# Statistics of the residual moved to the last quarter of the MLP, the mixer's front rebuilt, dequantisation in halves

**Trace summary.** How to read it: one execution, slowest core, us unless ns; L and a number is a source line. 1 busy time by engine, 2 the same in 40 slices (tenths; PEclk the granted TensorE clock), 3 DMA queues, 4 the chain that set the end, 5 groups by cost and what they waited for, 6 DMA issues and landing times.

```text
span 1662.2 us, 20168 instructions
## 1 busy us (share of the span) xinstructions
PE 1486.9 (89%) x6397; PEld 710.3 (43%) x6524; DVE 1203.5 (72%) x1451; ACT 1158.9 (70%) x1617; POOL 751.5 (45%) x598
## 2 busy tenths in 40 slices
PE   3667786677599999999999999999999999999998
PEld 3333443334244444444444444444444444444443
DVE  4997897979979888988889898888889722112112
ACT  2766657556769797978788797979788744444443
POOL 4568666673435354352525354353525332222222
PEclk9888988889799999999999999999999999999999
DMA  3023211232124344443445344444444434443442
GB/s 115 1 95 120 95 71 52 92 120 89 63 88 167 147 181 165 183 165 146 184 162 186 140 183 148 173 175 165 171 160 176 158 139 165 171 152 146 167 174 101
DMA packets 59104, 230.56 MB, mean 139 GB/s; under 512 B 6192, under 2 KB 23088, under 8 KB 43184
## 3 DMA queue, kind: packets, MB, share of 16 engines
q1 hardware_dynamic: 40688, 212.12, 34.1%
q10 hardware_dynamic: 16320, 15.73, 3.0%
q0 software_dynamic: 2048, 2.10, 0.6%
HBM read 135.43 MB, written 94.50 MB: 138 GB/s over the span
## 4 chain that ended last, share of the span: by engine, by line
issue 36%; PE 31%; POOL 20%; DVE 9%; ACT 3%; DMA 1%; POOLq 0%; SPq 0%; DVEq 0%; ACTq 0%
POOL g_lo L648 10%; PE bank L859 4%; PE bank L858 4%; PE bank L862 4%; POOL w_q L432 3%; PE bank L848 2%; PE bank L847 2%; PE bank L846 2%; DVE q_dif L368 2%; POOL emb_next L549 2%; POOL w_scaled L417 2%; POOL w_clip L422 1%; PE bank L770 1%; PE bank L786 1%; DVE err L373 1%
## 5 line engine op out<-in xcount | busy, mean ns | idle before, releaser
L648 POOL TENSOR_TENSOR g_lo<-mix,g_hi 128x512 bf16<-128x512 f32 x256 | 344.2, 1345 | 734.4 <-ACT mix L1059 734.4
L368 DVE SCALAR_TENSOR_TENSOR q_dif<-q_left,w_norm 128x1024 f32<-128x1024 uint8 x256 | 383.7, 1503 | 8.9
L859 PE MATMUL bank<-pj_w,g_hi 128*128 128x512 bf16 x1024 | 388.1, 379 | 0.9
L858 PE MATMUL bank<-pj_w,g_hi 128*128 128x512 bf16 x1006 | 381.3, 379 | 0.6
L1053 ACT ACTIVATE mix<-bank,c_bias 128x512 f32<-128x512 f32 x256 | 175.1, 684 | 258.3 <-PE bank L848 253.4
L1284 DVE SCALAR_TENSOR_TENSOR res<-bank,res 128x512 f32<-128x512 f32 x256 | 174.4, 744 | 219.8 <-PE bank L862 219.4
L309 ACT ACTIVATE q_left<-w_norm,q_max 128x1024 uint8<-128x1024 f32 x256 | 290.3, 1142 | 54.6 <-DVE w_norm L360 51.3
L373 DVE TENSOR_REDUCE err<-q_dif 128x16 f32<-128x1024 f32 x256 | 308.2, 1209 | 7.1 <-ACT q_dif L314 7.1
L314 ACT ACTIVATE q_dif<-q_dif,neg_top 128x1024 f32<-128x1024 f32 x256 | 292.0, 1141 | 8.4 <-DVE q_dif L368 8.4
L862 PE MATMUL bank<-pj_w,g_lo 128*128 128x512 bf16 x983 | 287.4, 379 | 1.5
L1058 ACT ACTIVATE g_hi<-mix 128x512 bf16<-128x512 f32 x256 | 160.0, 625 | 3.8
(11 more groups left out here) (160 smaller groups left out, 2024.1 us busy)
## 6 DMA issues: line engine op xcount, KB each, us to landing
acc_dram<-res SPq DMA_DIRECT2D x62, 1026.0 KB, 5.3
res<-acc_dram SPq DMA_DIRECT2D x62, 1026.0 KB, 5.3
x_sb<-x_dram SPq DMA_DIRECT2D x62, 768.0 KB, 6.2
out<-res SPq DMA_DIRECT2D x16, 1024.0 KB, 4.3
x_dram<-x_sb SPq DMA_DIRECT2D x16, 768.0 KB, 4.4
w_next<-w_fc ACTq DMA_DIRECT2D x15, 256.0 KB, 3.7
w_next<-w_proj ACTq DMA_DIRECT2D x15, 256.0 KB, 4.3
w_raw<-w_fc ACTq DMA_DIRECT2D x15, 256.0 KB, 2.8
```

What stands on the lines that cost most here:

```text
L368: dve.scalar_tensor_tensor(out=q_dif[:, s % RING, :], in0=q_left[:, s % RING, :], scalar=SHRINKS[s], in1=w_norm[:], op0=ALU.mult, op1=ALU. ...
L648: pool.tensor_tensor(g_lo[:, j % GR, :], act_g[:, j % GR, :], g_hi[:, j % GR, :], ALU.subtract).then_inc(g_lo_ready, 1)
L858: pe.matmul(bank[O_BANK + k][:], ghi, w_h, start=(c == 0), stop=False)
L859: pe.matmul(bank[O_BANK + k][:], ghi, w_l, start=False, stop=False)
```

**Timings so far.**

| | before |
|---|---|
| measured, median of 3 | 1663.68 us (1662.66 to 1667.21) |
| the profiled execution | 1664.05 us, span 1662.2 us |
| TensorE (PE) busy | 1486.9 us, 89% |
| VectorE (DVE) busy | 1203.5 us, 72% |
| ScalarE (ACT) busy | 1158.9 us, 70% |
| GpSimd (POOL) busy | 751.5 us, 45% |
| mean DMA rate | 139 GB/s |

**Task.**

```python
def tok(x, weight):                      # x: 16 x 512 ids, weight: 8000 x 64
    embs = weight[x]
    return einsum('bsd,btd->bst', embs, embs) / sqrt(64)          # 16 x 512 x 512

def mixer(x, gamma, beta, W_in, b_in, W_out, b_out, W_skip, b_skip):
    u = layernorm(x) * gamma + beta
    delta, b_proj, c_proj = split(u @ W_in + b_in, 3)             # 3 x 128
    a, tc = sigmoid(delta), tanh(c_proj)
    h_t = (1 - a_t) * h_{t-1} + a_t * b_t ;  y_t = h_t * tc_t     # scan over 512 tokens
    return y @ W_out + b_out + x @ W_skip + b_skip

def ffn(x, w_fc, w_proj):                # w_fc 2048 x 512, w_proj 512 x 2048
    # each weight: blocks of 64, 16 candidate scales, keep the one of least squared error, int5
    z = relu(x @ quant(w_fc).T)
    return (z * z) @ quant(w_proj).T

h = tok(ids, weight)
h = h + mixer(layernorm(h), ...)
h = h + ffn(layernorm(h), w_fc, w_proj)                           # out: 16 x 512 x 512 f32
```

**Modification.**

- Residual: the mixer no longer takes bn_stats of res and stores no reciprocal beside it. It stores res to a tensor of its own (h_dram). The first MLP quarter copies its sums, the others add them unscaled, and in the last quarter each group loads the residual too (into the memory of q_dif), takes the statistics there, and forms sum x reciprocal + residual in a pass of its own (finish_group).
- Mixer: the embeddings are gathered straight into two buffers, so the copies are gone; both reciprocal roots come from one power on 128x16 in place of two on 128x8 in a chain of seven operations; y is multiplied on VectorE in place of GpSimd, and the high bf16 parts of lhs and y are made on GpSimd in place of VectorE. The gathers stand earlier in GpSimd's order, the projections later in TensorE's and ScalarE's, and one semaphore at the step's start becomes three.
- Dequantisation: multiply, subtract and add go by halves (w_fc, w_proj), each with its own transposes and splits; in the MLP the second half's transposes come one group later.
- Prologue: the constants are waited for in groups, and the bias work is put behind the first front.

```diff
-SELECT_AT, SCALE_AT, CLIP_AT, WEIGHTS_AT = 4, 5, 6, 10
+SELECT_AT, SCALE_AT, CLIP_AT, WEIGHTS_AT = 4, 5, 6, (10, 14)
...
-        ACC = KT * D + KT
+        ACC = KT * D
         x_dram = nc.dram_tensor("x_dram", [SEQS, P, XPARTS * TOK], BF16).ap()
         acc_dram = nc.dram_tensor("acc_dram", [SEQS, P, ACC], F32).ap()
+        h_dram = nc.dram_tensor("h_dram", [SEQS, P, ACC], F32).ap()
...
-        emb_next = sb("emb_next", [P, KT, 2, EMB])
-        emb3 = sb("emb3", [P, KT, 3, EMB])
+        emb3 = sb("emb3", [P, 2, KT, 3, EMB])
...
+        def w_slot(half, par, part, c):
+            return fc_slot(par, part, c) if half == 0 else pj_slot(par, part, c)
+
+        def w_bank(half, banks):
+            return tiled(bank[banks[0]][:]) if half == 0 else bank[banks[1]][:]
+
+        def act_weights(act, u, half, par, c, banks):
+
+            act.wait_ge(w_t_ps[half], u + 1)
+            act.activation(w_slot(half, par, 0, c), w_bank(half, banks), ACT.Copy).then_inc(w_hi_ready[half], 1)
...
+        def half_of(t, half):
+            return t[:, half * D:(half + 1) * D]
+
+        def pool_multiply(pool, u, half):
+
+            scale = qs[:, 6, half * (NB // 2):(half + 1) * (NB // 2)].unsqueeze(2).to_broadcast([P, NB // 2, QB])
             pool.wait_ge(clip_ready, u + 1)
-            pool.tensor_tensor(blocks(w_clip[:]), blocks(w_scaled[:]), per_block(qs[:, 6, :]), ALU.mult).then_inc(deq_step, 1)
-
-        def pool_change(pool, u):
-
-            pool.wait_ge(deq_step, u * 2 + 1)
-            pool.tensor_tensor(w_clip[:], w_clip[:], w_raw[:], ALU.subtract).then_inc(deq_step, 1)
-
-        def pool_weight(pool, u):
-
-            pool.wait_ge(deq_step, u * 2 + 2)
-            pool.tensor_tensor(w_q[:], w_raw[:], w_clip[:], ALU.add).then_inc(w_q_ready, 1)
+            pool.tensor_tensor(blocks(half_of(w_clip, half)), blocks(half_of(w_scaled, half)), scale, ALU.mult).then_inc(deq_step[half], 1)
+
+        def pool_change(pool, u, half):
+
+            pool.wait_ge(deq_step[half], u * 2 + 1)
+            pool.tensor_tensor(half_of(w_clip, half), half_of(w_clip, half), half_of(w_raw, half), ALU.subtract).then_inc(deq_step[half], 1)
+
+        def pool_weight(pool, u, half):
+
+            pool.wait_ge(deq_step[half], u * 2 + 2)
+            pool.tensor_tensor(half_of(w_q, half), half_of(w_raw, half), half_of(w_clip, half), ALU.add).then_inc(w_q_ready[half], 1)
...
+        def pe_weights(pe, u, half, banks):
+
+            pe.wait_ge(w_q_ready[half], u + 1)
+            for k in range(KD):
+                at = half * D + k * P
+                last = pe.transpose(bank[banks[half]][:, k * P:(k + 1) * P], w_q[:, at:at + P], ident[:])
+            last.then_inc(w_t_ps[half], 1)
...
-            sp.dma_start(wc[:, :, 0:GATES], w_in_v).then_inc(consts_in, 16)
-            sp.dma_start(wc[:, :, GATES:GATES + D], w_skip_v).then_inc(consts_in, 16)
-            sp.dma_start(gamma_sb[:], gamma).then_inc(consts_in, 16)
-            sp.dma_start(beta_sb[:], beta).then_inc(consts_in, 16)
+            sp.dma_start(gamma_sb[:], gamma).then_inc(wi_in, 16)
+            sp.dma_start(beta_sb[:], beta).then_inc(wi_in, 16)
+            sp.dma_start(wc[:, :, 0:GATES], w_in_v).then_inc(wi_in, 16)
+            sp.dma_start(wc[:, :, GATES:GATES + D], w_skip_v).then_inc(ws_in, 16)
             sp.dma_start(b_in_sb[:], b_in).then_inc(consts_in, 16)
...
+            def store_h(p, e):
+                sp.wait_ge(h2_sb, p * 2 * KT + (e + 1) * KT)
+                sp.dma_start(h_dram[bass.ds(p * 2 + e, 1), :, :].rearrange("a p n -> p (a n)"),
+                             res[:, e, :]).then_inc(stored[e], 16)
...
+            def load_h(g, e):
+                sp.dma_start(h_sb[:, e, :], h_dram[bass.ds(g, 1), :, :].rearrange("a p n -> p (a n)")).then_inc(h_in[e], 16)
+
+            def after_group(n, g, g_next, e, ph, turn):
 
                 if g_next is not None:
                     sp.wait_ge(z_ps, n * 2 * HC + (e + 1) * HC)
                     load_x(g_next, e)
-                sp.wait_ge(o_added, n * 2 * KT + KT * (e + 1) + KT)
-                if to_out:
+                if turn and ph == PHASES - 2:
+                    sp.wait_ge(err_ready, CHUNKS * NS)
+                    load_h(g_next, e)
+                if ph == PHASES - 1:
+                    sp.wait_ge(out_ready, (n - ph * PAIRS) * 2 * KT + KT * (e + 1))
                     sp.dma_start(out[bass.ds(g, 1), :, :].rearrange("a (k p) d -> p (a k) d", p=P),
-                                 res[:, e, 0:KT * D].rearrange("p (k d) -> p k d", d=D)).then_inc(acc_out[e], 16)
+                                 res[:, e, :].rearrange("p (k d) -> p k d", d=D)).then_inc(acc_out[e], 16)
                 else:
+                    sp.wait_ge(o_added, n * 2 * KT + KT * (e + 1) + KT)
                     sp.dma_start(acc_dram[bass.ds(g, 1), :, :].rearrange("a p n -> p (a n)"), res[:, e, :]).then_inc(acc_out[e], 16)
                 sp.wait_ge(acc_out[e], n * 16 + 16)
-                if g_next is not None:
+                if g_next is None:
+                    return
+                if ph == 0 and not turn:
+                    sp.nop().then_inc(acc_in[e], 16)
+                else:
                     load_acc(g_next, e)
+                if ph == PHASES - 1:
+                    load_h(g_next, e)
...
-            def gather(p, e):
+            def gather(p, e, par):
 
                 if e == 0:
                     pool.tensor_copy(idx_now[:], idx[:, bass.ds(p * 2 * KT, 2 * KT)]).then_inc(idx_ready, 1)
                     pool.wait_ge(idx_ready, p + 1)
                     pool.tensor_tensor(idx_seen[:], neg_one[:, 0:1], neg_one[:, 0:1], ALU.mult)
                 for k in range(KT):
-                    pool.indirect_dma_start(emb_next[:, k, e, :], None, table,
+                    pool.indirect_dma_start(emb3[:, par, k, e, :], None, table,
                                             bass.IndirectOffsetOnAxis(ap=idx_now[:, e * KT + k:e * KT + k + 1], axis=0)
                                             ).then_inc(emb_in, 16)
 
-            def take_embeddings(p):
+            def repeat_first(p, par):
 
                 pool.wait_ge(emb_in, p * 2 * KT * 16 + 2 * KT * 16)
-                pool.tensor_tensor(emb3[:, :, 0:2, :], emb_next[:], one[:].unsqueeze(2).unsqueeze(3).to_broadcast([P, KT, 2, EMB]),
-                                   ALU.mult).then_inc(next_copied, 1)
-                pool.tensor_tensor(emb3[:, :, 2, :], emb_next[:, :, 0, :], one[:].unsqueeze(2).to_broadcast([P, KT, EMB]),
+                pool.tensor_tensor(emb3[:, par, :, 2, :], emb3[:, par, :, 0, :], one[:].unsqueeze(2).to_broadcast([P, KT, EMB]),
                                    ALU.mult).then_inc(emb3_ready, 1)
 
-            def rsqrt_pair(p):
-
-                base = p * 6
-                pool.wait_ge(var1_ready, p + 1)
-                pool.tensor_tensor(stat[:, 0], var1[:], eps[:], ALU.add).then_inc(rsqrt_step, 1)
-                pool.wait_ge(rsqrt_step, base + 1)
-                pool.tensor_tensor(stat[:, 1], stat[:, 0], neg_half[:], ALU.pow).then_inc(rsqrt_step, 1)
-                pool.wait_ge(rsqrt_step, base + 2)
-                pool.tensor_tensor(stat[:, 2], var1[:], stat[:, 1], ALU.mult).then_inc(rsqrt_step, 1)
-                pool.wait_ge(rsqrt_step, base + 3)
-                pool.tensor_tensor(stat[:, 3], stat[:, 2], stat[:, 1], ALU.mult).then_inc(rsqrt_step, 1)
-                pool.wait_ge(rsqrt_step, base + 4)
-                pool.tensor_tensor(stat[:, 4], stat[:, 3], eps[:], ALU.add).then_inc(rsqrt_step, 1)
-                pool.wait_ge(rsqrt_step, base + 5)
-                pool.tensor_tensor(stat[:, 5], stat[:, 4], neg_half[:], ALU.pow).then_inc(rsqrt_step, 1)
-                pool.wait_ge(rsqrt_step, base + 6)
-                pool.tensor_tensor(stat[:, 6], stat[:, 5], stat[:, 1], ALU.mult).then_inc(r12_ready, 1)
-
-            def scale_embeddings(p):
-
-                for which, r in ((1, 1), (0, 6)):
-                    if r == 6:
-                        pool.wait_ge(r12_ready, p + 1)
-                    pool.tensor_tensor(scaled[:, which], emb3[:, :, 0:2, :], stat[:, r].unsqueeze(3).to_broadcast([P, KT, 2, EMB]),
-                                       ALU.mult).then_inc(scaled_ready, 1)
-
-            def multiply_y(p, e):
-                pool.wait_ge(scan_done, 2 * p + e + 1)
-                pool.wait_ge(tanh_ready, 2 * p + e + 1)
-                pool.tensor_tensor(gate_y[:, e, :], mix[:, e, 3, :], gate_y[:, e, :], ALU.mult).then_inc(y_ready, 1)
-
-            def low_lhs(p, e):
+            def scale_embeddings(p, par):
+
+                pool.wait_ge(var2_ready, p + 1)
+                pool.tensor_tensor(r12[:], var2[:], neg_half[:], ALU.pow).then_inc(r12_ready, 1)
+                pool.wait_ge(r12_ready, p + 1)
+                for which in (1, 0):
+                    pool.tensor_tensor(scaled[:, which], emb3[:, par, :, 0:2, :],
```

(258 more changed lines are left out.)

195 lines of the change are left out of this document (102 added, 93 removed).

**Predicted.** It took a chain through GpSimd to pace the mixer and TensorE, busy nearly throughout, to limit the MLP. Mixer 46 + MLP 12 + prologue 5 - end 3 = 60 us less, 1604 us, range 1575 to 1636 us.

**After the run.** The edit saved 2.3% of the run time.

| | before | after |
|---|---|---|
| median | 1663.58 us | 1626.3 us (1625.33 to 1627.48) |
| ratio | | 0.9772, interval 0.9755 to 0.9789 |
| profiled execution's span | 1662.2 us | 1624.9 us |

The account below looks back on a forecast made before the run.

Parts of the forecast that it names:

- the mixer's term: Mixer: steps of 43 to 45 us where one takes about 50, about 46 us less over eight; most uncertain, 30 to 75.
- MLP, forecast 12 us less: MLP: halved dequantisation should remove most of TensorE's 1.2 us wait per unit, about 12 us in all.
- The end, forecast 3 us more: Last quarter: VectorE has room for statistics and finishing pass; only the last group's pass prolongs the end, by 3 us.
- Prologue, forecast 5 us less: Prologue: grouping the constants should give about 5 us.
- the removed wait of 8.5 us: Mixer: two buffers and earlier gathers should make the 8.5 us wait of a step nearly vanish.
- GpSimd's load of some 42 us: Every second mixer step: eight gathers, the bf16 high parts and dequantisation give GpSimd some 42 us, so not all comes through.
- The 7 us of statistics: Mixer: VectorE loses eight bn_stats of 0.68 us a step, with aggregation some 7 us.
- The strongest way to a slower kernel: GpSimd's additions delay split_y and weights, h loads delay last-quarter groups: mixer gains nothing, about 1672 us; chance of slower 0.04.

**Why the prediction was right, and which step of it missed.**

The time (1626.3 us) lay within the range of 1575 to 1636 us and on the forecast side, 22 us above the likeliest value of 1604 us. The kernel gained 37 us: 15.8 in the first three quarters of the MLP, where TensorE no longer waits for dequantised weights, 14.8 in the mixer, where it no longer waits for the embeddings but for other things, 9.6 in the prologue, less 2.9 at the end. The range held with some luck: the mixer's term, given as 30 to 75 us, fell outside of it, and the prologue gave 4.6 us more than forecast, for which the prediction had no reason.

A step of the mixer is called "with weights" below when a unit of quantised weights is dequantised, transposed and split in it, which is every second one.

**MLP, forecast 12 us less: held, 15.8 measured.** The forecast said that halving would take away TensorE's wait for the dequantised weights. It did: none is left (12.4 us before), and a unit of four groups fell from 74.85 to 73.40 us, eleven times. With GpSimd's operations in the old order again (both halves multiplied, both subtracted, both added) and the transposes of the second half still one group later, a unit took 74.04 us: 0.64 us came from finishing the first half early. The other 0.81 us came from the later transposes and the additions by halves, which were not tried apart.

**The end, forecast 3 us more: held, 2.9 measured.** Groups of the last quarter take 18.13 us in both kernels, with bn_stats (0.68 us) and the finishing pass (0.74 us) four times each in a group. Only the last group's pass is seen, 2.5 us; 0.4 us are transposes of the last unit that now fall into this quarter.

**Prologue, forecast 5 us less: 9.6 measured.** The forecast gave no row for its 5 us. TensorE's wait for the last of all constants, 16.6 us, became 9.4 us for those of the gates; the other 2.4 us are spread over the reordered work behind it. Nothing of this was tried apart. In six further traces with the changed prologue it took 53.1 to 55.6 us, against 54.8 here.

**Mixer, forecast 46 us less by steps of 43 to 45 us: this term missed, 14.8 measured.** The mechanism was there: the wait for the embeddings, 16.6 us in two steps, is gone, and y is multiplied in 0.69 us in place of 2.17. The step that failed is the count of what comes through. It took a step as 50 us on average and let 5 to 7 us of the removed wait of 8.5 us shorten every one, while steps without weights took 45 us (42 where nothing was gathered) and those with weights 56 us. Of the former, the three that gather did nearly as well as forecast, 4 to 5 us less, and took 40 to 41 us. The latter did not gain at all: from 55.5 to 56.1 us they went to 55.9 to 57.1 us, the last of them, with no further pair to prepare, from 51.3 to 49.9 us. What the runs showed:

- TensorE's waits over one pair of steps went from 28.1 to 24.9 us only. The embeddings' wait had in part covered VectorE's selection of scales and normalisation, 9.3 us at the head of a step with weights. Once TensorE came earlier, it stood for the centred embeddings (5.3 us) and for y (6.6 us) behind that work. With four of the eight gathers late again, the embeddings' wait was back at 8.1 us in each of the six steps that gather, steps without weights grew by 8 to 9 us, but steps with weights were 3 to 4 us shorter than in the changed kernel; the whole took only 14 us more. So half of the gathers alone is worth about as much as the mixer's entire gain, and the rest of what they took out of the waits went to VectorE's chain.
- GpSimd's new order put the dequantisation behind the power, the scaled embeddings and the split of y; TensorE waited 1.4 and 3.0 us for the weights and 2.3 us for their last split at the end of the step. With one half made ahead of the power and the other behind the scaled embeddings, and the split of y last, steps with weights took 52.3 to 53.1 us and the kernel 1619.5 us against about 1627 us. With all of it ahead of the power they took 59 us, since the scaled embeddings came 5 us late. The forecast had named GpSimd's load of some 42 us in such steps. Load was the wrong measure: with its bf16 high parts moved to VectorE, 53 us of its work over the mixer against 11 us more there, the mixer was 0.7 us shorter.
- The 7 us of statistics that VectorE lost in each step were counted as gain, at least in part. Put back (the new ones kept), 58 us of work made the kernel 12 us slower. TensorE's waits grew by only 2 us of that; its own work over the mixer took 291.8 us in place of 278.9, at a mean granted clock of 0.85 in place of 0.87. So this work mattered, but its time shows in TensorE's work, not in its waits; why the clock was lower, and whether it cost the time or only filled time in which TensorE would have stood, is open. The two pieces, 12 and 14 us, come to more than 14.8 us. A likely reading, not tried, is that the change also put work on the chains (the order above) and that each undoing meets waits that the other would share.

**The strongest way to a slower kernel that the prediction named, 1672 us (GpSimd's split of y and the weights come late, and the loads of the residual delay the last quarter): only its first half was seen,** as 0.2 to 1.6 us more in three of the four steps with weights. The loads delayed no group: 18.13 us with and without them.

What stays open: how much of the mixer's gain the single power and y on VectorE give by themselves, what the prologue's parts are worth, and what lowered TensorE's clock in the mixer where statistics or late gathers were put back.

**What to carry to other kernels.**

When the steps of a loop alternate between two kinds of work, read each kind by itself, from gates to gates; an average tells neither which wait ends last nor what hides under it. Before you count a removed wait as gain, look at what the other engines do during it: here 9.3 us of VectorE's work began under a wait of some 8 us and became the next limit. And an idle stretch on an engine is room for moved work only if it fits at the rates that hold there: 10.5 us of work (8.6 us where it stood before) in 5 us of room delayed what was more urgent. When a step grows, look whether TensorE waits longer or works longer: with the statistics put back 2 us of the mixer's 15 were waits, the rest the same matmuls, longer busy at a lower mean granted clock (0.85 in place of 0.87).

**What the runs showed of the hardware.**

A power on GpSimd costs nearly by the element here: 1.68 us on 128x8 (the first of the two before), 2.94 us on 128x16, where other operations on 128x8 took 0.20 us. One power on twice the size therefore saves less than the count of operations suggests: the chain of seven took 4.8 us (245.6 to 250.4 us in the trace before), the one took 2.9 us, behind two small operations of 0.17 us on VectorE.

VectorE and GpSimd hold each other up. The multiplication of w_norm (128x1024, two SBUF inputs) took 1.23 us in every execution before; after, it took 1.96 to 2.58 us in the four that met an operation of GpSimd:

```profile
200.54 1.90 POOL L428 TENSOR_TENSOR w_scaled<-w_raw,qs 128x1024 f32<-128x1024 f32 x1
200.94 2.58 DVE L372 TENSOR_TENSOR w_norm<-w_norm,qs 128x1024 f32<-128x1024 f32 x1
202.39 1.19 POOL L575 COPY idx_now<-idx 128x8 uint32 x1
```

Its 2.58 us are the 1.50 us that GpSimd's pass still had to go and 1.08 us more; the small copy behind it, 0.18 us at this place before the change, ended together with it. The 2.17 us of y on GpSimd were of the same kind. All sixteen multiplications before began 0.16 us into a pass of VectorE's search, which also has two SBUF inputs:

```profile
222.44 1.20 DVE L368 SCALAR_TENSOR_TENSOR q_dif<-q_left,w_norm 128x1024 f32<-128x1024 uint8 x1
222.60 2.16 POOL L590 TENSOR_TENSOR gate_y<-mix,gate_y 128x512 f32<-128x512 f32 x1 [3.42 <-DVE mix L1231]
```

The subtraction that makes the low parts, of the same size, took 1.16 us on GpSimd where no such pass ran, so some 1.0 us of each multiplication went to the meeting (an estimate from these times). On VectorE y took 0.69 to 0.74 us. The power took 2.94 us in the changed kernel and, with all of the dequantisation put ahead of it, 3.92 us where it began 1.1 us into such a pass. But the meeting is not always paid: in each of the seven powers of the changed kernel a pass of the search began 1.0 us after the power (226.23 us against 225.21) and took its usual 1.22 us.

The Trainium skill, page "SBUF — State Buffer", section "SBUF: two separate sides", says that a VectorE operation with two SBUF inputs and a GpSimd operation that reads SBUF exclude each other for a whole instruction, and that the one that starts first goes first. By that rule, the times of w_norm, of y and of the late power agree; the search inside the power does not, and there the measurement decides.
